# The masked transposed attention and its high and low halves, made per graph instead of per pair of graphs

### What is the reference?

```python
u = jnp.einsum('bid,bjd->bij', h, h) / temper
a = jax.nn.softmax(u, axis=-1)
delta = a * adjacency_matrix
attn = delta / (jnp.sum(delta, axis=-1, keepdims=True) + 1e-10)
hl = h @ wl.T + b_l
hs = h @ ws.T + b_s
hr = h @ wr.T + b_r
diag_a = jnp.diagonal(attn, axis1=1, axis2=2)
ctx = (jnp.einsum('bij,bjd->bid', attn * upper, hl) + diag_a[..., None] * hs
       + jnp.einsum('bij,bjd->bid', attn * lower, hr))
o = (ctx - mean) / jnp.sqrt(var + LN_EPS) * g + beta
```

### Which lines change?

The transposes of the two graphs signal one by one. Mask, high half and low half become one instruction per graph, each with a wait and a count of its own; `context` of graph b waits for the halves of graph b alone. The order of the work on each engine is otherwise the same, and network two is not touched.

```diff
--- before.py
+++ after.py
@@ -351,16 +351,15 @@
             def transpose_attn(it, k):
                 pe.wait_ge(delta_done, after(it, k, G, G))
                 for b in range(G):
-                    last = pe.transpose(ps_ctx[:, b, D:D + S], delta[:, b, :], ident)
-                last.then_inc(aT_psum, 1)
+                    pe.transpose(ps_ctx[:, b, D:D + S], delta[:, b, :], ident).then_inc(aT_psum, 1)
 
             def context(it, k, b):
                 pairs = [(aT_hi[:, b, m, :], aT_lo[:, b, m, :], proj_hi[:, b, m, :], proj_lo[:, b, m, :])
                          for m in range(2)]
-                pe.wait_ge(aT_hi_ready, after(it, k, 1, 1))
+                pe.wait_ge(aT_hi_ready, after(it, k, G, b + 1))
                 pe.wait_ge(proj_hi_ready, after(it, k, 2 * G, 2 * b + 2))
                 high_pass(pe, ps_ctx[:, b, 0:D], pairs)
-                pe.wait_ge(aT_lo_ready, after(it, k, 1, 1))
+                pe.wait_ge(aT_lo_ready, after(it, k, G, b + 1))
                 pe.wait_ge(proj_lo_ready, after(it, k, 2 * G, 2 * b + 2))
                 low_passes(pe, ps_ctx[:, b, 0:D], pairs).then_inc(ctx_psum, 1)
 
@@ -467,8 +466,9 @@
                 proj_high(it, k, 1, LEFT)
                 relu_hT(it, k + 1)
                 proj_high(it, k, 1, RIGHT)
-                act.wait_ge(aT_ready, after(it, k, 1, 1))
-                act.activation(aT_hi[:], aT[:], ACT.Copy).then_inc(aT_hi_ready, 1)
+                for b in range(G):
+                    act.wait_ge(aT_ready, after(it, k, G, b + 1))
+                    act.activation(aT_hi[:, b], aT[:, b], ACT.Copy).then_inc(aT_hi_ready, 1)
                 if (k + 1) % STEPS >= STREAMS:
                     high_hT(it, k + 1)
                 for i in split:
@@ -689,15 +689,17 @@
 
             def mask_attn(it, k):
 
-                dve.wait_ge(aT_psum, after(it, k, 1, 1))
-                a = ps_aT[:].unsqueeze(2).to_broadcast([P, G, 2, S])
-                mask = const[:, C_UPPER:C_UPPER + 2, :].unsqueeze(1).to_broadcast([P, G, 2, S])
-                dve.tensor_tensor(aT[:], a, mask, ALU.mult).then_inc(aT_ready, 1)
+                for b in range(G):
+                    dve.wait_ge(aT_psum, after(it, k, G, b + 1))
+                    a = ps_aT[:, b].unsqueeze(1).to_broadcast([P, 2, S])
+                    dve.tensor_tensor(aT[:, b], a, const[:, C_UPPER:C_UPPER + 2, :], ALU.mult).then_inc(aT_ready, 1)
 
             def attn_low(it, k):
-                dve.wait_ge(aT_ready, after(it, k, 1, 1))
-                dve.wait_ge(aT_hi_ready, after(it, k, 1, 1))
-                dve.tensor_tensor(aT_lo[:], aT[:], aT_hi[:].bitcast(F32), ALU.subtract).then_inc(aT_lo_ready, 1)
+                for b in range(G):
+                    dve.wait_ge(aT_ready, after(it, k, G, b + 1))
+                    dve.wait_ge(aT_hi_ready, after(it, k, G, b + 1))
+                    dve.tensor_tensor(aT_lo[:, b], aT[:, b], aT_hi[:, b].bitcast(F32), ALU.subtract
+                                      ).then_inc(aT_lo_ready, 1)
 
             def step(it, k):
                 proj_bias(it, k, 0)
```

### What does the profiler show before the change?

How to read it: one execution, slowest core, us unless ns; L and a number is a source line. 1 busy time by engine, 2 the same in 40 slices (tenths; PEclk the granted TensorE clock), 3 DMA queues, 4 the chain that set the end, 5 groups by cost and what they waited for, 6 DMA issues and landing times. The chain is left out here.

```text
span 1936.0 us, 37396 instructions
## 1 busy us (share of the span) xinstructions
PE 1797.3 (93%) x11840; PEld 1733.0 (90%) x11840; DVE 1571.7 (81%) x4163; ACT 1043.1 (54%) x2030; POOL 803.2 (41%) x819
## 2 busy tenths in 40 slices
PE   6999999999998999999879999999999999999996
PEld 6988888888988889888879999999999999999996
DVE  6888888888888888888877777777777777777775
ACT  5454454444545444544546566655666566566654
POOL 4544554445544555445562333323233332323333
PEclk9999999999999999999989999999999999999998
DMA  5001110011100110101211110011111001111100
GB/s 167 15 30 35 38 35 14 27 38 35 32 19 27 38 35 14 38 27 38 71 47 36 38 38 27 19 35 33 38 38 38 18 28 30 38 38 38 38 9 25
DMA packets 55991, 68.79 MB, mean 36 GB/s; under 512 B 3616, under 2 KB 54304, under 8 KB 55968
## 3 DMA queue, kind: packets, MB, share of 16 engines
q1 hardware_dynamic: 55968, 68.51, 11.1%
HBM read 43.33 MB, written 25.17 MB: 35 GB/s over the span
## 5 line engine op out<-in xcount | busy, mean ns | idle before, releaser
L509 POOL TENSOR_TENSOR n_proj_lo<-n_proj,n_proj_hi 128x384 fp32r<-128x384 f32 x256 | 264.3, 1053 | 297.8 <-ACT n_proj_hi L444 297.8
L67 PE MATMUL n_ps_w<-n_w_hi,hT_halves 128*128 128x384 f32 x1152 | 272.5, 344 | 0.2 <-DVE n_proj L687 0.2
L72 PE MATMUL n_ps_w<-n_w_hi,hT_halves 128*128 128x384 f32 x1152 | 262.7, 335 | 0.0
L77 PE MATMUL n_ps_w<-n_w_lo,hT_halves 128*128 128x384 f32 x1152 | 262.6, 335 | 0.0
L72 PEld LDWEIGHTS n_ps_w<-n_w_hi,hT_halves 128*128 128x128 f32 x1152 | 206.8, 188 | 0.0
L77 PEld LDWEIGHTS n_ps_w<-n_w_lo,hT_halves 128*128 128x128 f32 x1152 | 205.6, 188 | 0.0
L1157 POOL TENSOR_TENSOR n_c_sigma<-n_c_var,n_half 128x2 f32<-128x2 f32 x64 | 44.4, 694 | 378.2 <-DVE n_c_var L1268 378.2
L67 PEld LDWEIGHTS n_ps_w<-n_w_hi,hT_halves 128*128 128x128 f32 x1152 | 194.9, 189 | 0.5 <-DVE n_proj L687 0.5
L444 ACT ACTIVATE n_proj_hi<-n_proj 128x384 fp32r<-128x384 f32 x256 | 126.1, 517 | 88.8 <-DVE n_proj L687 88.1
L412 ACT ACTIVATE ctx_o<-ctx_o,n_c_shift,n_c_rstd 128x384 f32<-128x384 f32 x128 | 83.8, 702 | 162.6 <-DVE n_c_shift L581 162.6
L1314 DVE TENSOR_TENSOR n_wh_lo<-n_ps_wh,n_wh_hi 128x512 fp32r<-128x512 f32 x192 | 132.9, 692 | 44.6 <-ACT n_wh_hi L1071 44.6
(11 more groups left out here) (148 smaller groups left out, 5100.2 us busy)
## 6 DMA issues: line engine op xcount, KB each, us to landing
x_in<-x SPq DMA_DIRECT2D x64, 384.0 KB, 3.4
x<-x_out SPq DMA_DIRECT2D x32, 384.0 KB, 2.7
out<-x_out SPq DMA_DIRECT2D x32, 384.0 KB, 2.5
adj_in<-adj SPq DMA_DIRECT2D x64, 128.0 KB, 2.9
n_w_raw<-weights SPq DMA_DIRECT2D x12, 576.0 KB, 6.8
row<-rows SPq DMA_DIRECT2D x12, 192.0 KB, 5.6
const<-consts SPq DMA_DIRECT2D x1, 320.0 KB, 3.6
col<-columns SPq DMA_DIRECT2D x1, 6.0 KB, 7.8
```

Of the source, the lines that this page charges most:

```text
L67: pe.matmul(out, a_hi, b_hi, start=(i == 0), stop=False)
L72: pe.matmul(out, a_lo, b_hi, start=False, stop=False)
L77: last = pe.matmul(out, a_hi, b_lo, start=False, stop=(i == len(pairs) - 1))
L509: pool.tensor_tensor(proj_lo[:, b, m], proj[:, b, m], proj_hi[:, b, m].bitcast(F32), ALU.subtract).then_inc(proj_lo_ready, 1)
```

### What were the times without the change?

| what | before |
|---|---|
| time, median of 3 runs | 1938.52 us (1937.69 to 1939.93) |
| span of the profiled execution | 1936.0 us |
| PE (TensorE matmul) busy | 1797.3 us, 93% |
| DVE (VectorE) busy | 1571.7 us, 81% |
| ACT (ScalarE) busy | 1043.1 us, 54% |
| POOL (GpSimd) busy | 803.2 us, 41% |
| idle of PE before the first pass of `context` (L67), for aT_hi | 48.0 us |
| idle of PE before the second pass of `context` (L72), for aT_lo | 32.5 us |

### Faster or slower?

New time over old: 1.0144, so slower.

| | before | after |
|---|---|---|
| time, median | 1938.11 us (4 runs, 1936.72 to 1939.93) | 1966.18 us (4 runs, 1965.67 to 1967.29) |
| ratio | | 1.0144, 95% interval 1.013 to 1.0159 |
| span of the profiled execution | 1936.0 us | 1963.6 us |
| DVE busy | 1571.7 us | 1618.6 us |
| low half of the attention, DVE busy | 48.3 us in 64 instructions | 91.7 us in 128 instructions |

The account below looks back on a forecast made before the run. The prediction took VectorE as what sets the step in network one; its terms -13 + 5 - 2 = -10 us took 1938.5 us to 1928.5 us, with a range of 1920 to 1936 us.

Parts of the forecast that it names:

- VectorE sets the length of a step in network one: Network one, about half of the span: VectorE's nearly gapless chain sets the step, and TensorE's waits are its consequence.
- ScalarE can start on the first graph earlier: Steps without statistics: ScalarE starts near 504.68 instead of 504.78, cutting VectorE's 0.77 us idle; first low half near 505.15.
- The two low halves take 0.41 us each: Steps without statistics: the second low half follows directly, the pair ends near 505.9 instead of 506.33; -13 us over 32 steps.
- In the steps with the x statistics the split adds 0.16 us: 32 steps with statistics: fixed parts of 0.155 us (mask) and 0.14 us (low half), about half hidden; +5 us.
- VectorE's wait for TensorE at the context sum shrinks: Some steps with statistics: TensorE gets first halves 0.3 us earlier, taking part of a 0.60 us wait; about -2 us.
- The strongest way to the other side: The 0.40 us only moves into VectorE's next wait, fixed parts stay: +9 us, 1947.5 us; slower by over 0.2%: 0.07.

### Why was the prediction wrong?

The forecast was 1928.5 us, 10 us less, with a range of 1920 to 1936 us; the change took 1966.18 us, 28.1 us more.

The main cause: in half of the 64 steps of network one, VectorE's two low-half instructions (the subtractions `attn_low`) run while GpSimd is working, and each is held until GpSimd's current instruction ends. The pair took 2.11 us where one instruction for both graphs took 0.82 us. The second of the two is what costs: in the kernel before, the one low half fitted between two GpSimd instructions, losing little; split, its first part waits for the end of GpSimd's projection half (at 519.18 us of the trace), and GpSimd's scaling starts (519.13) before the second part can (519.4), so that the second takes 1.23 us for 0.4 us of work. Making GpSimd wait with the scaling until both low halves are done, with every instruction of the change in place, brought the time from 1966.18 to 1938.98 us. Making the low half one instruction again gave 1939.50 us.

Point by point:

1. *VectorE sets the length of a step in network one.* Right. Over six kernels the step without statistics is 13.00 or 13.01 us longer than the way from the start of the mask to the end of the low half, for steps from 14.80 us to 16.16 us. That alone would fit TensorE too, which waits for the same low halves; but over the rest of such a step (521.9 to 533.6 us of the trace of after) VectorE's timeline names no wait for TensorE, only three others: 0.15 and 0.19 us for its own instruction before, and 0.59 us for GpSimd's power on a value that VectorE had just made.
2. *ScalarE can start on the first graph earlier, so that VectorE's idle time before the low half shrinks.* Right: 0.30 us after, 0.77 us before, and the first low half began 1.04 us after the masks began (forecast: 1.08 us).
3. *The two low halves take 0.41 us each, one right behind the other, and end 0.40 us sooner, -13 us over 32 steps.* This is the step that failed: that the second follows directly, each at its price alone, with GpSimd's work in the same stretch put at nothing. The price of 0.41 us was taken from an instruction that reads one operand from PSUM (u_low from n_ps_ctx, 128x256) and carried to one that reads both from SBUF beside a busy GpSimd. The price itself holds where GpSimd does not hold them: 0.76 us for the pair. Instead of ending 0.40 us sooner the pair ended 0.89 us later, +28.5 us over 32 steps. With GpSimd's scaling and shifting left out and its projection half moved behind the pair, the pair took 0.76 us and ended 0.33 us sooner than one instruction under the same edits, and the change won 11.4 us (1932.80 to 1921.42 us; 8.6 us between the two profiled executions). So the forecast of 10 us is near what the split gives in a kernel in which GpSimd leaves VectorE alone, but this term was still too large: 0.33 us a step and not 0.40. Part of that is in the sum itself: it let the first low half start at 505.15 us of the trace of before, and from there two of 0.41 us end at 505.97, not at 505.9, which is 0.36 us sooner than the 506.33 of before.
4. *In the steps with the x statistics the split adds 0.16 us, +5 us.* Right in size: the second such step of each pass went from 15.15 to 15.29 us. There the only GpSimd instruction beside the pair was the power on two columns (552.13 to 552.94 us of the trace); it did not hold the pair, which took 0.76 us against 0.69 us for one.
5. *VectorE's wait for TensorE at the context sum shrinks, -2 us.* It shrank, from 7.5 us in 12 waits to 2.9 us in 7, so by 4.6 us where 2 were forecast, and for the most part not for the reason given, that TensorE gets the first halves sooner. The sign came, mostly by another way. The waits before:

```profile
DVE ctx_o L605 <- PE n_ps_ctx L77: 7.5, 12, 0.7
```

and after:

```profile
DVE ctx_o L605 <- PE n_ps_ctx L77: 2.9, 7, 0.4
```

These were waits behind a slow clock. In the kernel before, TensorE idled 1.18 and 0.78 us around the first pass of `context` in the first step with statistics, and then ran that context at half of the clock. The columns are the stretch, its length, PE busy (instructions), granted clock, DMA share and GB/s; the first stretch is that context, the second the same work one step later, where TensorE had not idled before the first pass:

```profile
537.50:540.70 3.20, 3.20 (x10) 0.50 0.00 0
...
553.40:555.20 1.80, 1.80 (x10) 1.00 0.00 0
```

A granted clock of 0.50 is the lower of the two levels, 1.2 GHz; the ten matmuls took 3.2 us instead of 1.8 us. Before, all 13 stretches of network one at that level fell in the first step with statistics, the one that waits for `context`. After the change they are 15, but only 8 fall in that step; the other 7 fall in a step without statistics, and such steps take 16.1 to 16.2 us with and without one. The first step with statistics took 15.3 us where it kept the full clock and 15.8 us where it did not, against about 15.9 us before. Five waits that are gone make about 3.1 of the 4.6 us (an estimate: five times the mean of before, 0.62 us); the rest is that those left are shorter, 0.4 us at most instead of 0.7. Why the stretches moved was not tried. In sum the steps with statistics took 1.4 us less over network one, where points 4 and 5 had forecast 3 us more.

6. *The strongest way to the other side* was named as: the idle time only moves into VectorE's next wait, 1947.5 us. The direction came, the mechanism did not. The waits of VectorE did not take up the gain (the largest, for GpSimd's power, stood at 44.8 us before and 44.9 after); the low half itself became longer, 2.11 us for the pair instead of 0.82 us, and so the time went past that figure.

The sign was in the trace of the kernel before. Two equal instructions of VectorE, 128x128 with both operands in SBUF, stand one behind the other while GpSimd works through three projection halves. The timeline there:

```profile
500.55 3.11 POOL L509 TENSOR_TENSOR n_proj_lo<-n_proj,n_proj_hi 128x384 fp32r<-128x384 f32 x3 [3.34 <-ACT n_proj_hi L444]
...
501.50 0.28 DVE L675 CUSTOM_DVE_ANT_0 n_delta_diag<-n_delta,const 128x128 f32<-128x128 f32 x1
...
501.70 1.09 DVE L675 CUSTOM_DVE_ANT_0 n_delta_diag<-n_delta,const 128x128 f32<-128x128 f32 x1
```

One takes 0.28 us and the other 1.09 us. Three more lines of that stretch show why. Narrower windows of the same timeline give where GpSimd's first and second of the three end, 501.56 (500.55 + 1.01) and 502.65 (500.55 + 2.10); the third ends at 503.66. VectorE's next instruction has two columns:

```profile
500.55 1.01 POOL L509 TENSOR_TENSOR n_proj_lo<-n_proj,n_proj_hi 128x384 fp32r<-128x384 f32 x1 [3.34 <-ACT n_proj_hi L444]
...
500.55 2.10 POOL L509 TENSOR_TENSOR n_proj_lo<-n_proj,n_proj_hi 128x384 fp32r<-128x384 f32 x2 [3.34 <-ACT n_proj_hi L444]
...
502.72 0.96 DVE L680 SCALAR_TENSOR_TENSOR n_eps_den<-n_den 128x2 f32<-128x2 f32 x1
```

The short one of the two starts at 501.50, just as a GpSimd instruction ends; the long one starts behind the next and closes at 502.79, 0.14 us after that one's end; the one of two columns closes at 503.68, 0.02 us after the end of the third. Their groups over network one, with shortest, median and longest time in ns, have one instruction each that ran while GpSimd did nothing, in the very first step:

```profile
L680 DVE SCALAR_TENSOR_TENSOR n_eps_den<-n_den x64: 156/958/966, 22.9 to 996.5; 128x2 f32<-128x2 f32 x64
L669 DVE SCALAR_TENSOR_TENSOR n_den<-n_z_sum,n_d_sum x64: 150/800/809, 22.5 to 994.6; 128x2 f32<-128x2 f32 x64
```

In the other 63 steps both are long, and so is the second product with the diagonal (L675). That is more than the change was about: 0.80 + 0.65 + 0.81 = 2.26 us a step, 142 us over 63 steps. This is an estimate of how long VectorE is held there, before and after alike, and not of what ordering these instructions would gain, which no run tried.

The one low half took 0.82 us beside GpSimd and 0.69 us in the steps with statistics. The Trainium skill, page "SBUF — State Buffer", section "Who interferes with whom", states the rule: a VectorE instruction with two SBUF inputs contends with a GpSimd instruction that reads SBUF, whoever comes first keeps the shared pair for its whole instruction, and the other fully blocks. This case agrees: 1.23 us for a second half beside GpSimd's scaling, 0.4 us without it. It also agrees in the other direction, where the two scalings took 2.43 us beside the low half and 2.00 us behind it. One GpSimd instruction did not fit it: the power on two columns of point 4, beside which the pair was not held.

That a shared pair of ports is the thing both wait for was not isolated as such; shown is that the GpSimd instruction that runs at the time makes the difference: with every instruction of the split in place, ordering GpSimd's scaling behind the pair brought it from 2.11 to 1.30 us, and keeping all of GpSimd's work away brought it to 0.76 us.

### What carries over to other kernels?

Before splitting a VectorE instruction whose operands both lie in SBUF, look at what GpSimd runs in the same stretch. Look too for VectorE instructions that take far longer than their size asks for: two columns in 0.96 us instead of 0.16 us were in the trace of before. Each further instruction is one more place where GpSimd's next instruction can go first, and then it costs that instruction's length and not the fixed part of its own. Price the parts from an instruction with the same kind of operands and the same company, and if the split is worth having, order GpSimd behind the parts with a wait: here one wait gave back 27 us, which is the time of before and no gain over it. Only with GpSimd kept away from both parts, in a kernel that leaves out part of its work, did the split gain: about 11 us over the unsplit kernel with the same left out.

### What did the runs show of the hardware that was not expected?

- A VectorE instruction of 256 columns took 0.96 and 1.23 us beside GpSimd and about 0.4 us alone; the hold ends with the GpSimd instruction (519.18 and 520.32), and the record closes 0.28 and 0.29 us later.
- Besides the low half, three VectorE instructions of nearly every step of network one show such a hold, in the kernel before as well. One of them has two columns: it took 0.96 us beside GpSimd's projection halves and 0.16 us in the one step without them.
- The record counts the hold as busy time, not as idle time: VectorE's busy share went up from 81% to 82% while the kernel became slower, and none of it appears among VectorE's waits. A mean duration that does not follow the size (756 ns for 256 columns, 755 ns for 512) is the trace of it.
- Not every GpSimd instruction holds: beside the power on two columns the pair of low halves took 0.76 us, as alone. Why was not tried.
- A wait added to an engine off the critical path (GpSimd, 25.8 us of new idle time in all) made the changed kernel 27 us faster, 1938.98 us instead of 1966.18 us.
